# A transformer block on one core: maxima in two pairs of PSUM banks, scores in three single banks, rotation and clearing moved between engines

**Profile.** One profiled execution on the slowest core, in us unless ns is written; L12 is line 12 of the kernel. 1 busy time (PEld: TensorE's weight loads), 2 busy tenths in 40 slices (PEclk: granted clock), 3 DMA queues, 4 the chain that ended last, 5 costly groups with the idle time before them and its releaser, 6 DMA issues.

```text
span 927.9 us, 15762 instructions
## 1 busy us (share of the span) xinstructions
PE 820.3 (88%) x4909; PEld 537.5 (58%) x4909; DVE 652.0 (70%) x1378; ACT 480.5 (52%) x797; POOL 553.2 (60%) x603
## 2 busy tenths in 40 slices
PE   4678698669899998999999999999989999899996
PEld 3555575335455544445444544545558878788885
DVE  6565699559898878789789885956534656556546
ACT  3355233337556664556565666676653443466641
POOL 7887325639687885786978789765140524244334
PEclk9899799889999999999999999999999999999998
DMA  6247942956332599154698112231469901233318
GB/s 221 74 164 185 246 142 76 108 98 166 106 95 81 143 161 238 39 132 115 132 196 212 34 49 75 69 114 54 130 226 233 255 22 62 88 110 96 106 39 268
DMA packets 98557, 119.72 MB, mean 129 GB/s; under 512 B 15592, under 2 KB 79147, under 8 KB 97323
## 3 DMA queue, kind: packets, MB, share of 16 engines
q1 hardware_dynamic: 95070, 110.32, 45.8%
q0 software_dynamic: 3408, 8.43, 2.6%
HBM read 57.66 MB, written 61.71 MB: 129 GB/s over the span
## 4 chain that ended last, share of the span: by engine, by line
PE 32%; POOL 28%; issue 24%; DMA 8%; DVE 4%; ACT 2%; SPq 2%; POOLq 0%; DVEq 0%; ACTq 0%
POOL qkp L955 7%; POOL avp L992 4%; PE mx L1819 3%; POOL rt L921 3%; PE st L1914 3%; PE o L1930 3%; POOL avp L974 3%; DMA mraw<-wmoe 3%; DMA ain<-sa 2%; POOL qksb L913 2%; PE pg L2021 2%; PE pu L2010 1%; POOL mraw L1013 1%; PE pg L2022 1%; PE pg L2023 1%
## 5 line engine op out<-in xcount | busy, mean ns | idle before, releaser
L1223 ACT ACTIVATE pt<-st 128x1024 f32<-128x1024 f32 (+3 forms) x320 | 273.7, 893 | 152.8 <-PE st L1914 76.6
L1427 DVE TENSOR_REDUCE mxp<-mx 128x1 f32<-128x512 f32 (+1 forms) x468 | 288.8, 663 | 77.3 <-PE mx L1819 57.2
L1819 PE MATMUL mx<-ks,qs 128*128 128x512 f32 (+3 forms) x640 | 228.0, 410 | 26.0 <-DVE mxp L1424 8.1
L1914 PE MATMUL st<-qs,ks 128*128 128x512 f32 (+3 forms) x640 | 193.2, 387 | 24.5 <-ACT pt L1223 22.8
L1819 PEld LDWEIGHTS mx<-ks,qs 128*128 128x128 f32 x640 | 114.8, 193 | 152.5 <-DVE mxp L1427 81.1
L1930 PE MATMUL o<-pt,v 128*17 128x512 f32 (+3 forms) x1280 | 149.6, 540 | 0.0
L1914 PEld LDWEIGHTS st<-qs,ks 128*128 128x128 f32 x640 | 111.9, 192 | 58.5 <-ACT pt L1223 42.7
L974 POOL TENSOR_TENSOR avp<-aexp,ain 128x256 f32<-128x256 f32 (+1 forms) x64 | 79.9, 1280 | 68.7 <-ACT aexp L1254 68.7
L955 POOL TENSOR_TENSOR qkp<-ain 128x256 f32<-128x256 f32 (+1 forms) x64 | 97.3, 1554 | 15.5 <-DMA ain<-sa 15.3
L992 POOL TENSOR_TENSOR avp<-avp 128x128 f32<-128x128 f32 (+2 forms) x144 | 92.7, 672 | 0.0
L1080 POOL DMA_INDIRECT yrows<-xin,rows x39 | 38.2, 980 | 70.4 <-ACT xin L1306 68.6
(11 more groups left out here) (254 smaller groups left out, 1606.6 us busy)
## 6 DMA issues: line engine op xcount, KB each, us to landing
hrows<-pad SPq DMA_DIRECT2D x17, 1032.0 KB, 9.7
mraw<-wmoe SPq DMA_DIRECT2D x17, 384.0 KB, 4.1
wsp<-mhi SPq DMA_DIRECT2D x17, 384.0 KB, 6.4
wsp<-mraw SPq DMA_DIRECT2D x17, 384.0 KB, 6.5
ain<-sa SPq DMA_DIRECT2D x16, 384.0 KB, 3.2
rows<-hrows SPq DMA_DIRECT2D x39, 129.0 KB, 2.1
qs<-sq SPq DMA_DIRECT2D x18, 256.0 KB
ks<-sq SPq DMA_DIRECT2D x18, 256.0 KB
```

The source lines that it names most:

```text
L1223: act.activation(pt[:, s % 2, pr, :, off:CH], st[pr][:, :, off:CH], ACT.Exp).then_inc(exped, 1)
L1427: dve.tensor_reduce(mxp[:, u % 2, r, pairs[0]:pairs[-1] + 1, e, k0 // CH], bank[:, 0:w * len(pairs)].rearrange("p (s k) -> p s k", k=w), A ...
L1819: last = pe.matmul(bank[:, n * w:(n + 1) * w], qs[g % 2][:, pair, e, q0:q0 + P], ks[g % 2][:, pair, k0:k0 + w], start=n == 0, stop=not dia ...
L1914: last = pe.matmul(st[pr][:, e, off:CH], ks[g % 2][:, pr, kb * P:(kb + 1) * P], qs[g % 2][:, pr, e, c * CH + off:(c + 1) * CH], start=True ...
```

**Old kernel.**

| What | Value |
|---|---|
| median of three runs | 934.64 us |
| the profiled execution, its own time | 929.76 us |
| its span | 927.9 us |
| busy share of the span: TensorE, VectorE, GpSimd, ScalarE | 88%, 70%, 60%, 52% |
| 200 to 300 us (loop), busy: TensorE, VectorE, GpSimd, ScalarE | 95.20, 87.60, 79.24, 58.95 us |
| 160 to 200 us (the loop's first steps), TensorE busy | 23.57 of 40 us |
| 210 to 590 us, maximum pieces wait for VectorE: weight loads | 64.3 us (L1427), 17.4 us (L1424) |
| GpSimd clears the second stack, L941 and L943 | 6.93 and 3.51 us, from 153.66 us on |
| GpSimd per projection tile, L913 and L921 (two of them) | 1350 ns, 1174 ns each |

**Computes.**

```python
xn = layernorm(x)
# token attention: per token, over its own 16 heads (heads x heads, causal)
A = softmax(causal(einsum('blhd,blgd->blhg', xn@Wq.T, xn@Wk.T)))
tok = einsum('blhg,blgd->blhd', A, xn@Wv.T)
# sequence attention: rotary, causal over 2048 tokens, 16 heads
h = rms(xn, w_ln1)
q, k = rope(h@wq + bq, h@wk + bk);  v = h@wv + bv
x2 = xn + softmax(causal(q@k.T / 4)) @ v @ wo
# mixture of experts: 8 experts, top 2, and a shared expert
h2 = rms(x2, w_ln2);  w, i = top_k(softmax(h2@w_router), 2)
y = x2 + sum over the chosen e of w_e * expert_e(h2) + sigmoid(h2@w_sh_eg) * shared(h2)
out = x + tok + y
```

**Change tried.** The maximum pieces of both heads of a pair become one operation over two neighbouring banks; there are two such slots in turn where there were three single banks, for all uses in the plan. The diagonal mask is added by TensorE for all pieces, where VectorE added it for the wide pieces of the loop. The scores have three single banks with one exponential each, where they had two pairs of banks with one exponential for two heads. In the projection, VectorE scales and adds the bias out of PSUM in one operation (before: ScalarE scaled, GpSimd added), and GpSimd adds the two halves of the rotation (before: VectorE). The second stack is cleared by transfers, where GpSimd cleared it. The token tiles start at step 4 and come every 8.5 steps, where they started at step 0 and came every 8.75. The first stack's transfers are issued one tile earlier, in three instalments of four.

```diff
 def pieces_by_gap():
-    cost = [p[5] * len(p[2]) + 100 for p in PIECES]
+    cost = [2 * p[4] * len(p[2]) + 200 for p in PIECES]
...
+TOKENS_FROM = 4
+def token_step(n):
+    return TOKENS_FROM + 17 * n // 2
 def split_step(n, after):
-    return 35 * n // 4 + after
+    return token_step(n) + after
...
-        mx = [ps(f"mx{i}", [P, CH], F32, p2) for i in range(3)]
-        st = [ps(f"st{i}", [P, 2, CH], F32, p2) for i in range(2)]
+        mxw = [ps(f"mx{i}", [P, 2, CH], F32, p2) for i in range(2)]
+        mx = [w[:, 0, :] for w in mxw]
+        st = [ps(f"st{i}", [P, CH], F32, p2) for i in range(3)]
...
             load_a(0)
             load_a(1)
-            sp.wait_ge(k_ones[1], 1)
+            zeros = zb[:, :].bitcast(F32)
+            for e, rows in ((0, slice(KROWS, P)), (1, slice(0, KROWS)), (1, slice(2 * KROWS, P))):
+                n = rows.stop - rows.start
+                for pair in range(2):
+                    sp.dma_start(qs[1][rows, pair, e, :].bitcast(F32).rearrange("p (a n) -> p a n", n=CH // 2),
+                                 zeros[rows, :].unsqueeze(1).broadcast_to([n, 2 * T // CH, CH // 2])).then_inc(q_zero[1], 16)
+            sp.dma_start(ks[1][2 * KROWS:P, :, :].bitcast(F32), ks[0][2 * KROWS:P, :, :].bitcast(F32)).then_inc(k_ones[1], 16)
             load_stack(1, slice(0, T), stk_in[1])
+            sp.wait_ge(q_zero[1], 16 * 6)
+            sp.wait_ge(k_ones[1], 16)
...
             for t in range(NT):
                 pool.wait_ge(e_qk, t + 1)
-                pool.tensor_tensor(qksb[:, par, :], qksb[:, par, :], bias[:, 0:2 * D], ALU.add).then_inc(biased, 1)
...
                 last.then_inc(rot_sin, 1)
+                pool.wait_ge(rot_cos, t + 1)
+                pool.wait_ge(rot_sin, t + 1)
+                pool.tensor_tensor(rt1[:, t % 3, :], rt1[:, t % 3, :], rt2[:, :], ALU.add).then_inc(roped, 1)
...
-            pool.memset(qs[1][:, :, :, :].bitcast(F32), 0.0).then_inc(q_zero[1], 1)
-            pool.memset(ks[1][96:128, :, :].bitcast(F32), 1.0).then_inc(k_ones[1], 1)
...
             def exp_pair(s, pr):
-                act.activation(pt[:, s % 2, pr, :, off:CH], st[pr][:, :, off:CH], ACT.Exp).then_inc(exped, 1)
+                for e in range(2):
+                    n = 4 * s + 2 * pr + e
...
+                    act.activation(pt[:, s % 2, pr, e, off:CH], st[n % 3][:, off:CH], ACT.Exp).then_inc(exped, 1)
...
+            def with_bias(t):
+                dve.scalar_tensor_tensor(out=qksb[:, t % 2, :], in0=pqk[t % 2][:, :], scalar=rms1[:, t:t + 1], in1=bias[:, 0:2 * D],
+                                         op0=ALU.mult, op1=ALU.add).then_inc(e_qk, 1)
...
             def take_max(i):
-                if i >= AHEAD and diagonal and len(pairs) == 1:
-                    dve.tensor_tensor_reduce(bank[:, 0:w], bank[:, 0:w], mmaxw[:, CH - w:CH], 1.0, 3.0 * NEG, ALU.add, ALU.max,
-                                             mxp[:, u % 2, r, pairs[0]:pairs[0] + 1, e, k0 // CH]).then_inc(mx_read, 1)
-                else:
-                    dve.tensor_reduce(mxp[:, u % 2, r, pairs[0]:pairs[-1] + 1, e, k0 // CH],
-                                      bank[:, 0:w * len(pairs)].rearrange("p (s k) -> p s k", k=w), AX.X, ALU.max).then_inc(mx_read, 1)
+                dst = mxp[:, u % 2, r, pairs[0]:pairs[-1] + 1, :, k0 // CH].rearrange("p s e -> p e s")
+                dve.tensor_reduce(dst, mxw[BANK_AT["piece", i] % 2][:, :, 0:w * len(pairs)].rearrange("p e (s k) -> p e s k", k=w),
+                                  AX.X, ALU.max).then_inc(mx_read, 1)
...
             dve.memset(alog[:, :, :], 0.0).then_inc(a_sum, 1)
-            dve.memset(mmaxw[:, 0:CH - P], 0.0)
-            small(dve.tensor_copy(mmaxw[:, CH - P:CH], cmask[:, 0:P]))
...
             def bank_use(kind, n):
-                bank = mx[at % 3]
-                if at >= 3:
-                    k, i = BANK_USES[at - 3]
+                bank = mx[at % 2]
+                if at >= 2:
+                    k, i = BANK_USES[at - 2]
...
             def scores(s, pr):
-                if s >= 1:
-                    pe.wait_ge(exped, 2 * s + pr - 1)
                 for e in range(2):
+                    n = 4 * s + 2 * pr + e
+                    if n >= 3:
+                        pe.wait_ge(exped, n - 2)
```

More of the change, by code:

```diff
@@ L87, in score_pieces @@
                 for pairs in ([[0, 1]] if 2 * w <= CH else [[0], [1]]):
-                    for e in range(2):
-                        out.append((u, r, pairs, e, b * CH, w, diagonal))
+                    out.append((u, r, pairs, b * CH, w, diagonal))
     return out
@@ L290, in block_program @@
         ctxs = sb("ctxs", [P, 2, CH // P, G * HD], F32, s12)
-        mmaxw = sb("mmaxw", [P, CH], F32, s12)
         s12.close()
@@ L302, in block_program @@
         kast = sb("kast", [P, 2, 2 * D], F32, s1)
-        rt1 = sb("rt1", [P, 2, 2 * D], F32, s1)
-        rt2 = sb("rt2", [P, 2, 2 * D], F32, s1)
+        rt1 = sb("rt1", [P, 3, 2 * D], F32, s1)
+        rt2 = sb("rt2", [P, 2 * D], F32, s1)
         sth = sb("sth", [P, 2, 4, P], F32R, s1)
@@ L409, in block_program @@
         tp = [ps(f"tp{i}", [P, CH], F32, p1) for i in range(2)]
-        pqk = [ps("pqk0", [P, CH], F32, p1)]
+        pqk, pka = [ps("pqk0", [P, CH], F32, p1)], [ps("pka0", [P, CH], F32, p1)]
         qt = [ps(f"qt{i}", [P, 4, P], F32, p1) for i in range(2)]
         pqk.append(ps("pqk1", [P, CH], F32, p1))
-        pka = [ps(f"pka{i}", [P, CH], F32, p1) for i in range(2)]
-        pva = [pqk[1], pka[0]]
+        pka.append(ps("pka1", [P, CH], F32, p1))
+        pva = [pqk[1], pka[1]]
         p1.close()
         p2 = ExitStack()
-        mx = [ps(f"mx{i}", [P, CH], F32, p2) for i in range(3)]
-        st = [ps(f"st{i}", [P, 2, CH], F32, p2) for i in range(2)]
+        mxw = [ps(f"mx{i}", [P, 2, CH], F32, p2) for i in range(2)]
+        mx = [w[:, 0, :] for w in mxw]
+        st = [ps(f"st{i}", [P, CH], F32, p2) for i in range(3)]
         o = ps("o", [P, CH], F32, p2)
@@ L457, in block_program @@
         e_a = sem("e_a")
-        biased = sem("biased")
         v_done = sem("v_done")
@@ L577, in block_program @@
         A_STEPS = {0: 0, 1: 1, 2: 2, 3: 3, MAXIMA: 5, EXPS: 8, SUMS: 9}
-        A_STEPS_PER_4 = 35
         a_steps = {}
         for t in range(NT):
-            base = t * A_STEPS_PER_4 // 4
+            base = token_step(t)
             for kind, step in A_STEPS.items():
@@ L621, in side_bank @@
             if (w, c) in EARLY_BANKED:
-                return mx[BANK_AT["side", EARLY_BANKED.index((w, c))] % 3]
+                return mx[BANK_AT["side", EARLY_BANKED.index((w, c))] % 2]
             return side[side_use[w, c] % 2]
@@ L628, in run_side, with factors_of @@
                     do(w, c)
+        def factors_of(t):
+            return 1 if t < 4 else 2 if t < 8 else 3
         block = ctx.enter_context(nc.Block())
@@ L710, in _ @@
             for t in range(NT):
-                ka_out(t)
                 if t >= 3:
                     qk_out(t - 3)
-                if t == FIRST_TILES + 3:
+                ka_out(t)
+                if t == FIRST_TILES + 2:
                     for par in range(2):
@@ L718, in _ @@
                     sp.wait_ge(q_zero[0], 1)
-                if FIRST_TILES + 3 <= t < FIRST_TILES + 7:
-                    for n in range(3):
-                        stack_part(0, 3 * (t - FIRST_TILES - 3) + n, slice(0, FIRST_COLS), stk_first)
+                if FIRST_TILES + 2 <= t < FIRST_TILES + 5:
+                    for n in range(4):
+                        stack_part(0, 4 * (t - FIRST_TILES - 2) + n, slice(0, FIRST_COLS), stk_first)
             qk_out(NT - 3)
@@ L831, in _ @@
                     fill_rows(s // 6)
-                if next_a < NT and s == (next_a - 1) * A_STEPS_PER_4 // 4:
+                if next_a < NT and s == token_step(next_a - 1):
                     load_a(next_a)
@@ L906, in _ @@
             pool.memset(v[:, :, :, HD:VC], 1.0).then_inc(v_ones, 1)
-            pool.wait_ge(bias_in, 16)
             pool.wait_ge(c_in, 16 * 3)
             for t in range(NT):
-                par = t % 2
                 pool.wait_ge(e_qk, t + 1)
-                pool.tensor_tensor(qksb[:, par, :], qksb[:, par, :], bias[:, 0:2 * D], ALU.add).then_inc(biased, 1)
[L914 to L918, removed]
+                if t >= 1:
+                    pool.wait_ge(roped, t)
+                src = qksb[:, t % 2, :].rearrange("p (q h f e) -> p q h f e", q=2, h=H, f=2)
+                dst = rt2[:, :].rearrange("p (q h f e) -> p q h f e", q=2, h=H, f=2)
                 sn_t = crot[:, NT * 16 + t * 32:NT * 16 + (t + 1) * 32].rearrange("p (q f e) -> p q f e", q=2, f=2)
@@ L923, in _ @@
                 last.then_inc(rot_sin, 1)
+                pool.wait_ge(rot_cos, t + 1)
+                pool.wait_ge(rot_sin, t + 1)
+                pool.tensor_tensor(rt1[:, t % 3, :], rt1[:, t % 3, :], rt2[:, :], ALU.add).then_inc(roped, 1)
                 if t == 0:
```

(103 more changed lines are left out.)

**Outcome.** Run time went up by 3.6%.

The changed kernel takes 964.2 us (median of four runs, 959.29 to 971.05), the kernel before 931.6 us in the same comparison (a fourth run, 928.58 us, joined the three): 1.036 times as long, with a 95% interval of 1.027 to 1.046. It is slower.

What follows compares the result with a forecast made beforehand. In the loop VectorE was taken as busy 87 of 100 us, with TensorE waiting for it most; GpSimd paced the projection. The sum was 934.6 - 8 - 10 - 5 - 3, about 909 us, 8 times in 10 between 882 and 942.

Steps and rivals of the forecast that it cites:

- that of ScalarE in the loop: In the main loop, split exponentials cost ScalarE 171 ns a pair, some 30 us, which its 40% spare time covers.
- a net 10 us over the loop: Main loop: 10 us gained net out of VectorE's 26 us, with 9 us of added mask products on TensorE.
- VectorE's saving: Main loop: paired maxima save VectorE some 160 ns a pair, 26 us over about 160 pairs in 380 us.
- Ahead of the loop: Before the main loop: 5 us gained by issuing a stack transfer a tile earlier, 3 us in the maxima.
- GpSimd's pace in the projection: Projection: GpSimd sets the pace, which stays, since two products remain and the bias add becomes an add of equal width.
- The loop's start: Start of main loop: 8 us gained by dropping GpSimd's two clears and the mask copy and starting token tiles later.
- the wait for the weight slice: Start of main loop: ScalarE's 9.3 us wait stays, as clearing transfers share one queue with stack and slice.
- The timing of the token tiles: Start of main loop: token tiles start four steps later, counted within the 8 us gained there.
- The strongest way to the other side: Main loop: two maxima slots and three score banks stall TensorE 0.3 us more in 160 steps, 957 us; slower, chance 0.18.

**Why the prediction was wrong.**

The main cause of the measured outcome: the scores lost one of four banks. Put into the kernel before alone, three score banks with split exponentials took it from 930.1 to 971.6 us, +41.4 us; and a kernel with all of the change's other parts except the paired maxima took 963.8 us with three score banks and 925.1 us with four. With three, a step's last score waits for the exponential of the step's first, so TensorE and ScalarE take turns inside each step, where with four a whole step of scores could be written while the exponentials of it began. TensorE's weight loads for scores waited 61 us for ScalarE with three banks and 23 us with four in the same 380 us of the loop.

**The step that failed** was that of ScalarE in the loop: "ScalarE pays 2 x 596 ns for what was 1021 ns [...], 171 ns a pair, some 30 us, but it has 40% to spare", and out of it "Of the saving I expect a net 10 us over the loop". The price was right (600 ns measured), and ScalarE could bear it: with four banks, splitting the exponentials made 927.9 us into 925.1. What the sum put at nothing is that the split came with a bank less. Spare time of an engine does not tell how long another one has to wait for a particular result of it. The loop was forecast 10 us shorter and came out 61 us longer, 591 against 530 us. Some 40 us of this are the bank: the kernel before with three score banks alone has a loop of 570 us, and with the change's other parts but single maxima it is 581 us on three banks and 543 on four. Some 9 us more are the timing of the token tiles (543 us with the new timing, 534 with the old). The rest was not taken apart; 7 us of it may be that the profiled execution was slower than the median.

**VectorE's saving.** A pair of maxima was forecast at 1210 ns and took 1222; TensorE's wait for VectorE's maxima in 380 us fell from 64 to 28 us. But it bought nothing that the runs can tell: with three score banks, paired maxima took 964.2 us and single ones 963.8, with intervals of about 1%. TensorE then waited for ScalarE, and VectorE stood idle 74 us for TensorE, where it had been 39. What paired maxima would give with four score banks was not measured: 4 banks for them, 4 for the scores and 1 for the result are 9, one more than the 8 that the kernel has to share out.

**Ahead of the loop** the direction was right and the size too small. Forecast were 5 us from the stack's earlier transfers and 3 us in the maxima; the loop started 18 us earlier. That GpSimd's pace in the projection stays was the wrong part of it: its products of the rotation took 907 ns each for 1174 before, and its last work on the rotation ended at 86.7 us for 99.5. No run tried the parts ahead of the loop one by one.

**The loop's start.** Forecast were 8 us from taking the clears off GpSimd. By the traces they were gained: the first unit ends 27 us earlier, 9 more than the loop's start; no run put the clears back alone. The forecast that the wait for the weight slice stays at 9.3 us was too kind: it took 12 to 23 us in the kernels with the earlier start, because the loop comes to it earlier and the slice lands only 8 to 12 us earlier. By the end of the second unit the lead of 27 us was 21 in the changed kernel.

**The timing of the token tiles** was counted only at the start. With four score banks, putting the old timing back took 925.1 to 915.4 us, on another chip; set against the kernel before on each, the new timing cost about 7 us. It is 10 us ahead at the end of the second unit and loses more than that later, in the stretch where a tile's input and a weight slice now wait behind the last group's stack.

**The strongest way to the other side** was given as 957 us, by two slots for maxima together with three score banks, 0.3 us a step. The outcome was on that side, and one half of its mechanism was at work: the missing score bank alone cost 39 to 41 us, 0.24 to 0.26 us in each of 160 steps, while the two slots cost nothing that the runs can tell. That 957 comes near the measured 964 is in part luck: neither the loss by the token tiles' timing nor the full gain ahead of the loop was in it. It was given a chance of 0.18, less than the saving, which needed TensorE's wait for VectorE to stay the longest.

A statement of the Trainium skill bears on the split: "Perfetto Trace Analysis", section "Optimizing Scalar/DVE Operations", says that where ScalarE is not saturated but causes bubbles elsewhere, breaking up its instructions may let work be completed sooner. The runs agree with it at most while the buffers stay: split on four banks, 2.8 us less, or 0.3%; split on three, 36 us more than unsplit on four. The same page of the Trainium skill, section "Matmul Optimizations", asks that all 8 PSUM banks be used. The kernels before and after both use all 8, and the changed one is slower; what the runs show is that it matters which stage has them.

**What to carry to other kernels.**

When a change moves buffers from one stage to another, write out for each stage which earlier result an operation now waits for, and how much work of the waiting engine lies between; an engine with 40% to spare can still stall its partner if the partner has one buffer less than a round needs, here three banks for four scores. Cut the operation and keep the buffers, or test both apart: here splitting was free and the missing bank cost 39 to 41 us. A gain at the start of a long loop is only kept if nothing that lands at its own time, as a transfer behind a long queue, is met earlier and waited for longer.

**What the runs showed of the hardware that was not expected.**

The same GpSimd multiplication, 128x256 elements in float32 with the same operands, took 1174 ns on average before and 907 ns after, while VectorE's product with the cosines went from 724 to 1002 ns. The traces show what goes with it, instruction by instruction. Before, 29 of the 32 multiplications took 1160 to 1246 ns, 28 of them partly beside VectorE's sum of the rotation's halves, which itself took 1208 to 1228 ns there and 680 ns in the two cases with no GpSimd arithmetic beside it. After, with that sum on GpSimd, 19 of the 32 take 715 to 770 ns, and 12 of the 13 longer ones run partly beside VectorE's cosine product. So moving the sum off VectorE is what made GpSimd faster as far as overlap in time can show it; no run moved it alone.

TensorE's granted clock fell to its lower level, 1.2 of 2.4 GHz, in the changed loop after a stretch with little matrix work. The changed kernel's windows (busy time, count, by engine, then the clock):

```profile
568.00:574.00 6.00, 3.46 (x31) 1.76 (x28) 0.42 (x1) 1.98 (x6) 5.31 (x5) 0.94 0.41 134
574.00:584.00 10.00, 9.10 (x32) 4.23 (x24) 1.81 (x3) 5.83 (x12) 3.26 (x3) 0.52 0.00 1
584.00:594.00 10.00, 9.78 (x54) 4.83 (x52) 7.75 (x11) 6.01 (x14) 9.12 (x11) 1.00 0.27 94
```

TensorE was busy 3.46 of 6 us, then ran at 0.52 for about 10 us, with 32 matrix instructions where the next 10 us at full clock have 54. It can be a part of the cost, but not the cause that sets three banks apart from four: over the loop the mean granted clock was 0.94 with three score banks and 0.95 with four; and in the kernel before it went from 0.98 to 0.96 with three, of 518 us of busy TensorE some 10 us by an estimate from these rows, where the kernel took 41.4 us longer. For the profiled execution of the changed kernel, 0.93 after 0.98, the same estimate gives up to 27 us of 531; but the kernel with four score banks, at 0.95, took 925.1 us, so a lower clock than before does not by itself explain the slower kernel.
